# Setup and expert stage of a two-layer gated cross-attention kernel: constants by DMA, statistics first, routing in halves, results scattered by expert

## The chip, the cores and the metric

The kernel is one program on one core of a Trainium2 chip. It is judged by the device time of one execution, in microseconds (us); three executions of the kernel before took 3452.22, 3452.82 and 3453.23 us. The engines are named as in the profile: PE (TensorE matmuls), PEld (TensorE weight loads), DVE (VectorE), ACT (ScalarE), POOL (GpSimd) and SP (SyncE, which here only issues DMAs; its queue is SPq).

## The reference, cut to what matters

The residual `x` is 32 batches of 56 tokens of 256 features, 1792 tokens in all; the context is 32 batches of 1500 rows of 128.

```python
x = x + tanh(g_xattn[0]) * L0_xattn(layernorm(x), ctx, ...)   # 16 heads of 16, layer-normed q and k
x = x + tanh(g_ffn[0])   * L0_ffn(layernorm(x), ...)          # fp8-quantised gated FFN
x = x + tanh(g_xattn[1]) * L1_xattn(layernorm(x), ctx, ...)   # 16 heads of 128
x = x + tanh(g_ffn[1])   * L1_ffn(layernorm(x), ...)          # top-1 of 8 experts:

def L1_ffn(h):                       # h: 1792 tokens x 256
    capacity = 1792 // 8             # 224
    gates = softmax(h @ w_gate)
    e     = argmax(gates)            # one expert for each token
    place = number of earlier tokens with the same expert
    kept  = place < capacity         # later tokens get nothing
    y     = gelu(h @ w1[e]) @ w2[e]  # 256 -> 1024 -> 256
    return gates[e] * y * kept
```

The place of a token counts all tokens ahead of it, so the second half of the tokens needs the choices of the first half.

## The kernel before

Tokens lie in 16 tiles of 112 rows (`TT` = 112, `NT` = 16); the residual stays in SBUF in `resid` from the first load to the last store. The program is a row of blocks with a barrier of all engines at each border, every engine with its own list of instructions in each block: `setup`, `layer0_attention`, `ffn_prepare`, `ffn_run`, `layer1_attention`, `moe_route`, `moe_experts`, `moe_combine`. Waits are written by hand on semaphores; an engine runs its list in order. The two attentions and the FFN are loops over batches and tiles and take most of the time. The change touches the first block (and the first steps of the second) and the last three.

**setup.** SP issues the loads of x (two DMAs, L436 and L437) and then of the weights (the last are eight small pieces, `wo_par`, L444). POOL makes constants, issues 14 small loads, and then fills by memset the spare rows (partitions 96 to 127) of the two buffers `key_stack` (L499 to L505) and of `q_diag` (L500). DVE waits for the weights, takes the head means out of them (L515, L518, L522), makes `row_parity`, `bv_sum` and `bv_cols` (L525 to L531), and then does the layer norm of x (`norm.vector`): 16 statistics (L341), 16 aggregates (L344), variance plus epsilon (L346), an inverse root with ACT's help (L350 to L356), and 16 normalisations into `normed` (L359). PE transposes `normed` (L290), ACT and DVE copy the result from PSUM into `normed_t`, and eight groups of q follow (PE L589, L598; ACT L618 to L630; DVE L549 to L559). When four groups are ready (semaphore `q_read`), SP copies them by 12 DMAs from `q_hi` and `q_lo` into `q_stack` (L451), and again for the other four; the block ends when all 24 have landed.

**First steps of layer0_attention.** SP loads the context rows of batch 0 (`rows_raw`, three DMAs, L754, and `rows_d`, L758). PE clears a bank (L924) and transposes these rows (L837); keys, values and maxima of batch 0 follow from them, and then the loop over pairs of batches.

**moe_route.** Norm as above, PE transposes, 32 small matmuls for the router's logits (L2336), then one chain of small DVE instructions on all 16 tiles at once (L2376 to L2409) with an exponential by ACT and a count of earlier tokens by PE (L2343, L2345) between. It ends in the slot of each token, `put_i`. POOL then writes the 16 tiles of `normed` to `dispatch_scratch` in HBM by one indirect DMA each (L2325), ordered by expert; SP loads the weights of experts 0 and 1 meanwhile.

**moe_experts.** SP loads the dispatched rows back in one DMA (L2425), PE transposes all 16 tiles (L290), and a loop runs over the 8 experts: 224 rows through `w1` (L2458), ACT's gelu (L2487), `w2` (L2470), DVE's copy from PSUM (L2499), and SP's store to `expert_scratch` (L2430).

**moe_combine.** POOL gathers each tile's rows back from `expert_scratch` by 16 indirect DMAs (L2512); DVE adds them, weighted, to `resid` (L2520); SP stores the output in four DMAs (L2528).

Of the kernel before, what the change touches and what calls it, by code (L numbers as in the profile page):

```python
# [38 lines left out]
LN_EPS = 1e-5  # L39

# [130 lines left out]
class Chain:  # L171


    def __init__(self, eng, sem):
        self.eng, self.sem, self.n = eng, sem, 0

    def mark(self, ins):
        ins.then_inc(self.sem, 1)
        self.n += 1
        return self.n  # L180

    def settle(self):

        self.eng.wait_ge(self.sem, self.n)


class Kit:


    def __init__(self, nc, inputs, out):  # L190
        self.nc, self.i, self.out = nc, inputs, out
        self.keep = ExitStack()

# [21 lines left out]
def make_persistent(k):  # L215
    k.psum = k.keep.enter_context(k.nc.psum_tensor("psum", [P, 8 * BANK], F32))
    sb = lambda name, shape, dt=F32: k.sbuf(k.keep, name, shape, dt)
    k.resid = sb("resid", [TT, NT, D])
# [96 lines left out]
class Norm(Turner):  # L315
# [22 lines left out]
    def vector(self, v, chain):  # L338
        k = self.k
# [7 lines left out]

        v.wait_ge(self.stats, self.norms)
# [23 lines left out]
def layer0_memory(k, s):  # L372
# [24 lines left out]
    k.key_lo = sb("key_lo", [P, 2, 3, BANK], F16)  # L397
    with ExitStack() as tmp:
        k.wq = k.sbuf(tmp, "wq", [P, DK, D])
# [4 lines left out]
        k.q_lo = k.sbuf(tmp, "q_lo", [P, 2, TOK], F16)  # L404
# [7 lines left out]
    k.rows_d = sb("rows_d", [DCA, DC])  # L412
# [7 lines left out]

def setup(k):
# [4 lines left out]
     q_rstd, q_var, q_hat, q_done, vec, gates_rd, stacked, act_own, q_read) = k.sems(  # L426
        "ld_x", "ld_small", "ld_w", "consts", "pool_own", "w_ready", "pe_small", "small_ready",
        "q_full", "q_cen", "q_log", "q_rstd", "q_var", "q_hat", "q_done", "vec", "gates_rd",
        "stacked", "act_own", "q_read")
    GROUP = 4 * TT  # L430

    with nc.Block() as block:
        @block.sync
        def _(sp):
# [11 lines left out]

            for h in range(2):
                sp.wait_ge(q_read, 4 * (h + 1))
                for p in range(4):
                    for part, src in enumerate((k.q_hi, k.q_hi, k.q_lo)):  # L450
                        sp.dma_start(k.q_stack[32 * part:32 * part + 32, 4 * h + p, :],  # L451
                                     src[32 * p:32 * p + 32, h, :]).then_inc(stacked, 16)
            sp.wait_ge(stacked, 16 * 3 * HPAIRS)

        @block.gpsimd
        def _(g):
# [39 lines left out]

            for n in range(2):
# [3 lines left out]
                g.wait_ge(consts, 2 + 5 * n)  # L501
                g.memset(k.key_stack[n][PARTS:PARTS + 2, :, 2, SPAN0:BANK], UP * UP).then_inc(consts, 1)
                g.wait_ge(consts, 3 + 5 * n)
                g.memset(k.key_stack[n][PARTS:PARTS + 1, :, 2, SPAN0:BANK], 0.0).then_inc(consts, 1)
                g.memset(k.key_stack[n][PARTS:PARTS + 1, :, :, 0:SPAN0], UP * UP).then_inc(consts, 1)  # L505
            g.wait_ge(consts, 10)

        @block.vector
        def _(v):
            chain = Chain(v, vec)  # L510
# [22 lines left out]
            v.wait_ge(ld_x, 32)  # L533
            norm.vector(v, chain)

            v.wait_ge(ld_small, 16 * 14)
# [65 lines left out]
        def _(a):  # L602
# [7 lines left out]
            for n in range(9):  # L610
                if n < 8:
                    h, buf = n // 4, n % 2
                    a.wait_ge(q_full, n + 1)
                    if n >= 2:
# [3 lines left out]
                    a.activation(k.qtmp[:, buf, :], src, ACT.Identity, bias=k.bias_c[:, h:h + 1]  # L618
                                 ).then_inc(act_own, 1)
# [89 lines left out]
def layer0_attention(k):  # L709
    nc, i = k.nc, k.i  # L710
    (full, free_a, free_v, m_full, m_free, s_full, shift_done, exp_done, pv_done, rstd, khat, hi_done, lo_done,
     q_forms, dup_rows, row_ready, o_read, rs_own, att_ready, resid_done, loaded, consts) = k.sems(
# [3 lines left out]
             "row_ready", "o_read", "rs_own", "att_ready", "resid_done", "loaded", "consts")))  # L716
# [7 lines left out]
    CONSTS = 9  # L724
# [24 lines left out]
    with nc.Block() as block:  # L749
        @block.sync  # L750
        def _(sp):
            def load(batch):
                for b in range(3):
                    sp.dma_start(  # L754
                        k.rows_raw[:, 4 * b:4 * b + 4, :],
                        i["ctx"][bass.ds(batch, 1), b * STEP0:b * STEP0 + SPAN0, :].rearrange(
                            "o (c p) d -> p (o c) d", p=CH0)).then_inc(loaded, 16)
                sp.dma_start(k.rows_d[:, :],  # L758
# [356 lines left out]
        def _(g):  # L1115
# [52 lines left out]
            for h in range(2):  # L1168
                normalise(0, h)
# [1442 lines left out]
```

## Time and profile before

| what | us |
|---|---|
| median of three executions | 3452.82 |
| the profiled execution | 3454.71 |
| its span in the trace | 3453.0 |
| PE busy in the span | 2948.4 |
| DVE busy | 2307.1 |
| ACT busy | 2065.2 |
| POOL busy | 1276.2 |
| `setup` ends (first instruction of the next block) | 108.1 |
| `moe_route` begins | 3236.9 |
| first matmul of expert 0 | 3317.7 |
| first gather of `moe_combine` | 3426.0 |

Times in the trace count from the span's start; the execution itself is 1.7 us longer than its span. Where a time "to landing" is given for a DMA, it runs from the issue to the semaphore that tells of its end.

### The profile page before, as it was taken

The numbers are of one execution on the slowest core, as the hardware profiler recorded it, in microseconds if no ns is written. First come the engines' busy times: TensorE is split into PE (matmuls) and PEld (weight loads), VectorE is DVE, ScalarE is ACT, GpSimd is POOL, SyncE is SP. The second block draws the span as 40 slices with busy tenths as digits, with TensorE's granted clock in tenths as the row PEclk, the third lists the DMA queues.
The fourth block names the chain that finished last, engine by engine and source line by source line (L and its number), as shares of the span: only waits on it lengthen the run. The fifth ranks groups of instructions, "written<-read, shape, count | busy, mean of one in ns | idle before, by whom it ended". The sixth has DMA issues, their size and how long they took to land. (4 is left out here: it accounts for less than half of the span.)

```text
span 3453.0 us, 87862 instructions
## 1 busy us (share of the span) xinstructions
PE 2948.4 (85%) x34164; PEld 2090.5 (61%) x34164; DVE 2307.1 (67%) x3329; ACT 2065.2 (60%) x2759; POOL 1276.2 (37%) x706
## 2 busy tenths in 40 slices
PE   3599999999999999954388999999989999999666
PEld 1266666666666666632246777777767777777555
DVE  6366766766666667578866777777777777777401
ACT  1377777777777777622335666666666666666211
POOL 6123222222222232132403555555555555555211
PEclk9799999999999999966689999999999999999778
DMA  1333333333333333220023111111111111110233
GB/s 37 78 76 79 79 82 81 75 80 76 82 77 75 76 79 79 57 86 0 11 110 132 48 48 48 48 48 48 48 49 48 48 48 48 48 48 16 72 122 129
DMA packets 138188, 225.72 MB, mean 65 GB/s; under 512 B 22391, under 2 KB 98968, under 8 KB 136505
## 3 DMA queue, kind: packets, MB, share of 16 engines
q1 hardware_dynamic: 135257, 215.00, 21.7%
q8 instruction: 280, 4.59, 0.6%
q0 software_dynamic: 2528, 5.12, 0.5%
q14 instruction: 123, 1.01, 0.1%
HBM read 119.59 MB, written 22.21 MB: 41 GB/s over the span
## 5 line engine op out<-in xcount | busy, mean ns | idle before, releaser
L2233 POOL TENSOR_TENSOR probs_lo<-probs,probs_hi 125x896 f16<-125x896 f32 x384 | 734.1, 1912 | 749.9 <-ACT probs_hi L2067 749.9
L2061 ACT ACTIVATE probs<-shifted,mask_bias 125x896 f32<-125x896 f32 x384 | 400.1, 1042 | 494.1 <-DVE shifted L2108 489.2
L1043 DVE TENSOR_REDUCE maxima<-psum 112x1 f32<-112x496 f32 (+1 forms) x1024 | 510.1, 544 | 170.1 <-PE psum L822 166.5
L1147 POOL TENSOR_TENSOR kc<-kc,krs 128x1536 f32<-128x1536 f32 x64 | 220.3, 3442 | 745.3 <-ACT krs L980 745.3
L1968 PE MATMUL psum<-rows_hi,probs_hi 125*128 125x129 f16 x2688 | 478.0, 221 | 18.1 <-POOL probs_lo L2233 11.3
L2155 DVE CUSTOM_DVE_ANT_0 masked<-psum,bias_row 128x1500 bf16<-128x1500 f32 x224 | 385.3, 1720 | 144.2 <-PE psum L1925 133.8
L1972 PE MATMUL psum<-rows_hi,probs_lo 125*128 125x129 f16 x2688 | 476.6, 221 | 0.0
L1970 PE MATMUL psum<-rows_lo,probs_hi 125*128 125x128 f16 x2688 | 475.9, 220 | 0.0
L2108 DVE TENSOR_TENSOR shifted<-psum,shift 125x896 f32<-125x896 f32 x384 | 417.4, 1087 | 66.3 <-PE psum L1953 66.0
L996 ACT ACTIVATE probs<-psum 124x896 f32<-124x896 f32 x384 | 354.9, 924 | 134.3 <-PE psum L808 134.3
L2067 ACT ACTIVATE probs_hi<-shifted,mask_bias 125x896 f16<-125x896 f32 x384 | 394.3, 1027 | 0.0
L1953 PE MATMUL psum<-q_hi,ctx_hi 128*125 128x448 f16 x768 | 280.6, 365 | 48.8 <-DVE shifted L2108 33.5
L822 PE MATMUL psum<-key_hi,q_block 128*112 128x496 f16 (+1 forms) x768 | 280.2, 401 | 29.8 <-DVE maxima L1043 27.1
L1968 PEld LDWEIGHTS psum<-rows_hi,probs_hi 125*128 125x128 f16 x2688 | 262.9, 98 | 66.7 <-POOL probs_lo L2233 29.1
L808 PEld LDWEIGHTS psum<-q_diag,key_stack 128*124 128x124 f16 (+1 forms) x3328 | 241.1, 133 | 64.5 <-issue 28.4
L1970 PEld LDWEIGHTS psum<-rows_lo,probs_hi 125*128 125x128 f16 x2688 | 264.0, 98 | 20.4 <-issue 0.2
L1953 PE MATMUL psum<-q_hi,ctx_lo 128*125 128x448 f16 x768 | 271.5, 353 | 0.0
L1953 PE MATMUL psum<-q_lo,ctx_hi 128*125 128x448 f16 x768 | 271.4, 353 | 0.0
L1972 PEld LDWEIGHTS psum<-rows_hi,probs_lo 125*128 125x128 f16 x2688 | 262.7, 98 | 0.0
L808 PE MATMUL psum<-q_diag,key_stack 128*124 128x112 f16 (+1 forms) x3328 | 253.9, 220 | 8.1 <-ACT probs L996 4.4
L846 PE MATMUL psum<-ctx_t,wk 128*128 128x496 f32 x384 | 200.8, 607 | 14.6 <-ACT ksq L959 14.6
L1925 PE MATMUL psum<-ctx_hi,q_hi 128*128 128x500 f16 x672 | 180.9, 377 | 31.9 <-DVE resid L2165 24.0
(370 smaller groups left out, 5409.0 us busy)
## 6 DMA issues: line engine op xcount, KB each, us to landing
key_stack<-key_hi SPq DMA_DIRECT2D x512, 96.0 KB
key_stack<-key_lo SPq DMA_DIRECT2D x256, 96.0 KB
rows<-in_ctx_dram SPq DMA_DIRECT2D x32, 750.0 KB
bias_row<-bias_scratch SPq DMA_DIRECT2D x32, 750.0 KB, 4.0
rows_raw<-in_ctx_dram SPq DMA_DIRECT2D x96, 248.0 KB
w<-in_L_ffn_w_dram SPq DMA_DIRECT2D x16, 1024.0 KB, 7.5
q_hi_scratch<-q_stage_hi SPq DMA_DIRECT2D x4, 1792.0 KB, 5.7
q_lo_scratch<-q_stage_lo SPq DMA_DIRECT2D x4, 1792.0 KB, 10.1
```

Of the source, the lines that this page charges most:

```text
L808: last = pe.matmul(dst[:, (m % 4) * TT:(m % 4 + 1) * TT], k.key_stack[odd][:, m, b, cols], k.q_diag[odd][:, m, :, :], start=True, stop=True)
L996: a.activation(k.probs[j % 2][0:CH0, :, :], scores_bank((0, CH0)), ACT.Exp, scale=SCALE0 / (UP * UP)).then_inc(exp_done, 1)
L1043: last = v.tensor_reduce(k.maxima[:, m, c:c + 1], k.bank(maxima_bank(m, b), (0, TT), hi - lo, lo), AX.X, ALU.max)
L1953: last = pe.matmul(dst, ctx, q[odd][:, h * HALF:(h + 1) * HALF], start=(n == 0), stop=(n == 2))
L1968: pe.matmul(dst[:, t // 3, at:at + DC + 1], p_hi, rows_hi, start=(j == 0 and t % 3 == 0), stop=False, skip_group_check=True)
L1970: pe.matmul(dst[:, t // 3, at:at + DC], p_hi, rows_lo, start=False, stop=False, skip_group_check=True)
L1972: last = pe.matmul(dst[:, t // 3, at:at + DC + 1], p_lo, rows_hi, start=False, stop=(j == CHUNKS - 1), skip_group_check=True)
L2061: a.activation(k.probs[j % 2][0:CH1, :, :].rearrange("p h c -> p (h c)"), src, ACT.Exp, bias=bias, scale=SCALE1 / (UP * UP)).then_inc(p_do ...
L2067: a.activation(k.probs_hi[j % 3][:, :], src, ACT.Exp, bias=bias, scale=SCALE1 / (UP * UP)).then_inc(hi_done, 1)
L2108: v.tensor_tensor(k.shifted[j % 2][:, :, :], k.banks(S, 2, (0, CH1), HALF), k.shift1[odd][0:CH1, :].rearrange("p (h c) -> p h c", h=2), AL ...
L2155: v.tensor_tensor_reduce(k.masked[:, :, :], shared(3, (0, P), SPAN1), k.bias_row[:, :, :], 1.0, -3e38, ALU.add, ALU.max, k.max_f[:, m:m + ...
L2233: g.tensor_tensor(k.probs_lo[j % 3][:, :], k.probs[j % 2][0:CH1, :, :].rearrange("p h c -> p (h c)"), k.probs_hi[j % 3][:, :], ALU.subtrac ...
```

## The change

**setup.** The residual's buffer becomes `rows_all`, 260 columns for each row instead of 256 (`resid` is its first 256). DVE does the norm's statistics first, before the weights' means (`norm.vector` is cut into `statistics` and `rows`). POOL fills one row of 512 elements, `tail_row`, and SP copies it 24 times into each `key_stack` by DMA. SP issues the loads of batch 0's context rows in `setup`, between the two halves of the `q_stack` copies; the block no longer waits for these copies: POOL waits for them in the next block, before `diagonal`. The filling of `values_b` moves behind that wait.

**moe_route.** The logits are made transposed, 8 x 448 at a time, and turned back by PE; ACT alone copies from PSUM; the routing chain runs twice, on 8 tiles each, and POOL's scatter of the first 8 tiles starts after the first. What is scattered is the residual row itself with four more columns: mean, inverse deviation, weight (0 columns in an empty slot) and the token's number. SP stores the whole residual into the output first, and at the end of the block loads the slots in four DMAs.

**moe_experts.** DVE normalises the loaded rows; a quarter of the tiles is transposed ahead of expert 0 and the others behind experts 0, 2 and 4; the loop is written out. DVE adds the expert's result, weighted, to the residual rows in the slot, and POOL scatters them into the output by token number (out-of-range numbers, the empty slots, are dropped). `moe_combine` is gone.

```diff
@@ setup, SP
+            sp.wait_ge(consts, 4)
+            for n in range(2):
+                sp.dma_start(k.key_stack[n][PARTS:P, :, :, :].rearrange("p m b c -> p (m b) c"),
+                             k.tail_row[PARTS:P, :].unsqueeze(1).to_broadcast([P - PARTS, 3 * HPAIRS, BANK])
+                             ).then_inc(tails, 16)
             for h in range(2):
+                if h == 1:
+                    sp.wait_ge(q_full, 8)
+                    load_rows(k, sp, 0)
                 sp.wait_ge(q_read, 4 * (h + 1))
...
-            sp.wait_ge(stacked, 16 * 3 * HPAIRS)
+            sp.wait_ge(tails, 32)
@@ setup, POOL
+            g.memset(k.tail_row[PARTS:P, :], 0.0).then_inc(consts, 1)
...
             for n in range(2):
-                tail = k.key_stack[n][PARTS:P, :, :, :]
-                g.memset(tail, 0.0).then_inc(consts, 1)
...
-                g.memset(k.key_stack[n][PARTS:PARTS + 1, :, :, 0:SPAN0], UP * UP).then_inc(consts, 1)
@@ setup, DVE
+            v.wait_ge(ld_x, 32)
+            norm.statistics(v, chain)
             v.wait_ge(ld_w, 16 * (5 + HPAIRS))
...
-            v.wait_ge(ld_x, 32)
-            norm.vector(v, chain)
+            norm.rows(v, chain)
@@ layer0_attention
-            load(0)
             sp.wait_ge(full, ring.written("pro", 0, (0, "T", 2)))
-            load(1)
+            load_rows(k, sp, 1)
...
             blocks(0)
+            g.wait_ge(k.q_stacked, 16 * 3 * HPAIRS)
             diagonal(0, 0)
+            ones_columns(1)
@@ moe_route, SP
+            sp.dma_start(k.out.rearrange("(t b) s d -> (b s) t d", b=2), k.resid[:, :, :]).then_inc(k.out_kept, 16)
             for par in range(2):
                 load_expert(k, sp, par, par, k.w1_loaded, k.w2_loaded)
+            sp.wait_ge(scattered, 16 * NT)
+            for q in range(GROUPS):
+                sp.dma_start(k.slots[:, 4 * q:4 * q + 4, :], k.dispatch[q * GC:(q + 1) * GC, :].rearrange(
+                    "(t p) d -> p t d", p=TT)).then_inc(k.rows_in[q], 16)
@@ moe_route, POOL
             for t in range(NT):
+                if t % HALF_T == 0:
+                    g.wait_ge(indices, t // HALF_T + 1)
                 g.indirect_dma_start(k.dispatch, bass.IndirectOffsetOnAxis(ap=k.put_i[:, t:t + 1], axis=0),
-                                     k.normed[:, t, :], None).then_inc(scattered, 16)
-            g.wait_ge(scattered, 16 * NT)
+                                     k.rows_all[:, t, :], None).then_inc(scattered, 16)
@@ moe_experts
+        @block.gpsimd
+            for t in range(NT):
+                g.wait_ge(mixed, t + 1)
+                g.indirect_dma_start(rows, bass.IndirectOffsetOnAxis(ap=k.slots[:, t, TOKEN_AT:ROW].bitcast(I32),
+                                                                     axis=0),
+                                     k.slots[:, t, 0:D], None, bounds_check=TOK - 1, oob_is_err=False
+                                     ).then_inc(out_done, 16)
+    TURN_BEHIND = {0: 1, 2: 2, 4: 3}
...
+            for e in range(EXPERTS):
+                v.wait_ge(expert_done, e + 1)
+                for half in range(2):
+                    t = 2 * e + half
+                    v.scalar_tensor_tensor(out=k.slots[:, t, 0:D], in0=k.bank(4 + e % 2, (0, TT), D, half * D),
+                                           scalar=k.slots[:, t, WEIGHT_AT:WEIGHT_AT + 1], in1=k.slots[:, t, 0:D],
+                                           op0=ALU.mult, op1=ALU.add).then_inc(mixed, 1)
```

On POOL, at the end of its list in `setup`, stood before, behind the last of the small loads:

```order
L495 DMA gates_raw<-in_g_ffn_dram 1x2x1
L499 MEMSET key_stack 32x12288
L500 MEMSET q_diag 32x896
L502 MEMSET key_stack 2x8x16
L504 MEMSET key_stack 1x8x16
L505 MEMSET key_stack 1x24x496
L499 MEMSET key_stack 32x12288
```

and stands now:

```order
L525 DMA gates_raw<-in_g_ffn_dram 1x2x1
L527 MEMSET tail_row 32x512
L529 MEMSET tail_row 2x16
L531 MEMSET tail_row 1x16
L533 MEMSET tail_row 1x496
L536 MEMSET q_diag 32x896 x2
```

The wide memsets of both `key_stack` buffers (the second buffer's five repeat the first's) have left POOL's list.

On SP, from the last weights to the first instructions of the next block (behind the branch of L432), stood before:

```order
L444 DMA wo_par<-in_L_xattn_Wo_dram 16x2x256 x8
L451 DMA q_stack<-q_hi 32x1792 x2
L451 DMA q_stack<-q_lo 32x1792
L432 UNCONDITIONAL_BRANCH
L750 UNCONDITIONAL_BRANCH
L754 DMA rows_raw<-in_ctx_dram 124x4x128 x3
L758 DMA rows_d<-in_ctx_dram 16x128
```

where the two `q_stack` rows come eight times, and stands now, with the two `q_stack` rows four times on either side of the loads (shown once):

```order
L465 DMA wo_par<-in_L_xattn_Wo_dram 16x2x256 x8
L470 DMA key_stack<-tail_row 32x24x512 x2
L481 DMA q_stack<-q_hi 32x1792 x2
L481 DMA q_stack<-q_lo 32x1792
L434 DMA rows_raw<-in_ctx_dram 124x4x128 x3
L437 DMA rows_d<-in_ctx_dram 16x128
L453 UNCONDITIONAL_BRANCH
```

Two copies into `key_stack` came in behind the weights, and the four context loads moved from the next block's start to the middle of the `q_stack` copies.

On PE, from the start of `moe_route` through the first half's count, stood before (`normed` transposed whole, then the router, then the count):

```order
L290 MATMUL psum<-ident,normed 128x112 x32
L2336 MATMUL psum<-w_router,normed_t 112x8 x32
L2343 MATMUL psum<-chosen,earlier 112x128
L2345 MATMUL psum<-chosen,ones_tt 112x120
```

and stands now (`logits_t` is the transposed logits, turned back four tiles at a time):

```order
L2381 MATMUL psum<-ident,normed 128x112 x16
L2390 MATMUL psum<-normed_t,w_router 8x448 x2
L2381 MATMUL psum<-ident,normed 128x112 x8
L2398 MATMUL psum<-ident,logits_t 112x8 x4
L2407 MATMUL psum<-chosen,earlier 112x64
L2411 MATMUL psum<-chosen,ones_tt 112x56
```

Of the repeating rows one of each kind is shown: in full the order is 16 transposes, a wide pair, 8 transposes, a wide pair, 4 turns back, 8 transposes, a wide pair, 4 turns back (the first half's logits are ready here), a wide pair, 4 turns back, the first half's count, 4 turns back, the second half's count.

## Rows read from the trace of the kernel before

**Rows 1.** The page's first line: span and instructions.

```profile
span 3453.0 us, 87862 instructions
```

**Rows 2.** Chain that ended last, 3180 to 3460 us, shares of the span by line.

```profile
by line: POOL back L2512 4.7%; issue 1.8%; DMA back<-expert_scratch,get_i 1.0%; POOLq L2508 0.5%; DVE resid L2520 0.5%; DVEq L2508 0.1%; PEldq L2508 0.0%
```

**Rows 3.** Timeline of setup (start, duration in us, engine, line): DVE and POOL.

```profile
15.78 0.75 DVE L515 TENSOR_REDUCE wmean<-wq 128x16 f32<-128x256 f32 x2 [15.78 <-DMA wo_par<-in_L_xattn_Wo_dram]
...
17.21 5.52 DVE L518 TENSOR_SCALAR wmean<-wmean 128x64 f32<-128x64 f32 x1
...
24.56 19.84 DVE L531 COPY bv_cols<-bv_sum 128x224 f32<-128x224 f32 x1
33.94 10.33 POOL L499 MEMSET key_stack<- 32x12288 f16 x1
...
45.65 10.01 POOL L505 MEMSET key_stack<- 1x11904 f16 x1
...
50.86 4.83 DVE L346 TENSOR_SCALAR var_eps<-moments 112x16 f32<-112x16 f32 x1
...
57.13 5.26 DVE L359 TENSOR_SCALAR normed<-resid,moments,rstd 112x256 f32<-112x256 f32 x16
```

**Rows 4.** The loads of x into `resid`, from issue to landing.

```profile
DMA to landing us min/median/max: 6.1/7.6/9.1
```

**Rows 5.** Timeline of SP's queue: x's second load, then the first blocks' border.

```profile
1.26 0.55 SPq L437 DMA_DIRECT2D resid<-in_x_dram  x1
...
87.31 1.24 SPq L451 DMA_DIRECT2D q_stack<-q_hi  x2
...
105.49 0.59 SPq L451 DMA_DIRECT2D q_stack<-q_lo  x1
108.11 5.40 SPq L754 DMA_DIRECT2D rows_raw<-in_ctx_dram  x3
...
113.56 2.90 SPq L758 DMA_DIRECT2D rows_d<-in_ctx_dram  x1
```

**Rows 6.** Timeline of PE at the start of layer0_attention.

```profile
109.37 1.86 PE L924 MATMUL psum<-sums_t 128*128 128x448 f32 x2 [15.02 <-POOL values_d L1124]
...
119.99 2.74 PE L837 MATMUL psum<-ident,rows_raw 124*128 124x124 f32 x12 [8.76 <-DMA rows_d<-in_ctx_dram]
```

**Rows 7.** Timelines of moe_route: DVE, then POOL.

```profile
3247.61 5.26 DVE L359 TENSOR_SCALAR normed<-resid,moments,rstd 112x256 f32<-112x256 f32 x16
...
3269.66 0.29 DVE L2376 COPY logits<-psum 112x128 f32<-112x128 f32 x1 [12.22 <-PE psum L2336]
...
3276.11 0.17 DVE L2406 CAST put_i<-m_put 112x16 int32<-112x16 f32 x1
...
3277.30 1.08 POOL L2325 DMA_INDIRECT dispatch_scratch<-normed,put_i  x1 [39.36 <-DVE get_i L2407]
...
3296.14 0.94 POOL L2325 DMA_INDIRECT dispatch_scratch<-normed,put_i  x1 [0.30 <-issue]
```

**Rows 8.** Timelines of SP and PE at the start of moe_experts.

```profile
3300.47 0.36 SPq L2425 DMA_DIRECT2D normed<-dispatch_scratch  x1
...
3310.47 5.83 PE L290 MATMUL psum<-ident,normed 112*128 112x112 f32 x32 [36.12 <-DMA normed<-dispatch_scratch]
3317.66 6.32 PE L2458 MATMUL psum<-normed_t,w 128*128 x32 [1.37 <-DVE normed_t L306]
```

**Rows 9.** DMA issues from 3200 us on: the scatter, median us to landing.

```profile
dispatch_scratch<-normed,put_i POOLq DMA_INDIRECT x16, 2.5
```

**Rows 10.** Timeline of DVE: the copy behind expert 0 and behind expert 7.

```profile
3331.06 0.69 DVE L2499 COPY normed<-psum 112x512 f32 x1 [14.10 <-PE psum L2470]
...
3421.77 0.69 DVE L2499 COPY normed<-psum 112x512 f32 x1 [12.27 <-PE psum L2470]
```

**Rows 11.** Busy time by window: PE, PEld, DVE, ACT, POOL, then PEclk, DMA.

```profile
3314.00:3316.00 2.00, 2.00 (x14) 2.00 (x13) 1.00 (x2) 0.84 (x2) 0.00 (x0) 0.56 0.00 0
```

**Rows 12.** Timelines of moe_combine: DVE's additions beside POOL's gathers.

```profile
3432.43 1.67 DVE L2520 SCALAR_TENSOR_TENSOR resid<-back,m_w,resid 112x256 f32<-112x256 f32 x4 [9.96 <-DMA back<-expert_scratch,get_i]
...
3433.43 1.08 POOL L2512 DMA_INDIRECT back<-expert_scratch,get_i  x1 [0.30 <-issue]
```

More of the change, by code:

```diff
@@ L338, in vector, with statistics @@
     def vector(self, v, chain):
+        self.statistics(v, chain)
+        self.rows(v, chain)
+    def statistics(self, v, chain):
         k = self.k
@@ L751, in _ @@
         def _(sp):
[L752 to L758, printed above, removed]
-                             i["ctx"][bass.ds(batch, 1), MAIN:KEYS, :].rearrange("o p d -> p (o d)")
-                             ).then_inc(loaded, 16)
             def stack(nb, nxt):
@@ L2348, in _, with turn @@
-            last.then_inc(counted, 1)
+            def turn(g):
+                if g >= 2:
+                    pe.wait_ge(copied, C0 + DK * (g - 1))
+                for t in range(4 * g, 4 * g + 4):
+                    norm.wait_tiles(pe, t + 1)
+                    for c in range(DK):
+                        last = pe.transpose(turned_bank(g, c)[:, (t % 4) * TT:(t % 4 + 1) * TT],
+                                            k.normed[:, t, c * P:(c + 1) * P], k.ident[0:TT, 0:TT])
+                last.then_inc(turned, 1)
@@ new lines, in count @@
+            def count(h):
+                pe.wait_ge(chosen, h + 1)
+                first = h * HALF_T
+                counts = counts_bank(h)
+                pe.matmul(counts, k.earlier[:, :], k.chosen[:, first:first + HALF_T, :], start=True, stop=False,
+                          skip_group_check=True)
+                for t in range(first + HALF_T - 1):
+                    to = max(t + 1, first)
+                    last = pe.matmul(counts[:, (to - first) * EXPERTS:], k.ones_tt[:, :],
+                                     k.chosen[:, t:t + 1, :].to_broadcast([TT, first + HALF_T - to, EXPERTS]),
+                                     start=False, stop=(t == first + HALF_T - 2), skip_group_check=True)
+                last.then_inc(counted, 1)
@@ L2355, in _, with copy, read_wide @@
-            a.activation(k.e_gates[:, :, :], k.logits[:, :, :], ACT.Exp).then_inc(exp_done, 1)
+            def copy(g):
+                a.wait_ge(turned, T0 + g + 1)
+                for c in range(DK):
+                    a.activation(k.normed_t[:, c, g * GC:(g + 1) * GC], turned_bank(g, c), ACT.Identity
+                                 ).then_inc(copied, 1)
+            def read_wide(g):
+                a.wait_ge(wide_full, g + 1)
+                a.activation(k.logits_t[:, g, :], wide_bank(g), ACT.Identity).then_inc(wide_read, 1)
@@ L2357, in _, with exps @@
+            def exps(h):
+                a.wait_ge(shifted, h + 1)
+                half = slice(h * HALF_T, (h + 1) * HALF_T)
+                a.activation(k.e_gates[:, half, :], k.logits[:, half, :], ACT.Exp).then_inc(exp_done, 1)
+            norm.scalar(a)
+            copy(0)
+            copy(1)
+            read_wide(0)
+            copy(2)
+            read_wide(1)
+            copy(3)
+            read_wide(2)
+            read_wide(3)
+            exps(0)
+            exps(1)
         @block.vector
```

430 lines of the change are left out of this document (225 added, 205 removed).

## The prediction

> **What bounds the kernel now.** I read the page first, then the chain of waits, then the timelines of the first 120 and the last 220 us. The span is 3453.0 us [rows 1], of which PE works 85%. But PE's work is nearly all in the attentions and the FFN, between about 120 and 3237 us, and there the order of instructions stays as it is. So the change can act only through the ends, and the question is what sets the pace there. At the far end it is a row of transfers: the chain goes back through POOL's gathers, 4.7% of the span with 1.8% issue and 1.0% of DMA [rows 2]; PE has been done for 30 us. In setup it is DVE. There the reader should look at three instructions that are far too long for their size: L518 takes 5.52 us for 64 columns, L531 19.84 us for 224, L346 4.83 us for 16, while L359 needs 5.26/16 = 0.33 us for 256 columns [rows 3]. L531 ends at 44.40, and POOL's memset of the second `key_stack` (L499) at 44.27; L346 ends at 55.69, and POOL's L505 at 55.66. Ends that coincide to about 0.1 us in both places tell me that DVE stands still until a wide memset of POOL ends.
>
> **Setup.** The four wide memsets (10.33 and 10.01 us, twice) go. What is left behind POOL's small loads are memsets of at most 32 x 896, done by about 17 us. DVE's list now begins with the statistics. A load of x lands at most 9.1 us after its issue [rows 4], and the last is issued at 1.26 [rows 5], so x is there at 10.4; the statistics take 50.86 - 44.40 = 6.5 us [rows 3], to 16.9, with L346 short to 17.1. The weights have landed by then (15.78). L515 takes 17.21 - 15.78 = 1.4, L518 0.2 instead of 5.52, L522 to L529 24.56 - 22.73 = 1.8, L531 0.3: 20.8. From L346 to the first normalisation lie 57.13 - 55.69 = 1.4 us, of which ACT's root was a part and is ready early now: about 1.0. So `normed` begins at about 22.0 instead of 57.13: **-35.1**. Behind it the same instructions follow to the first four groups of q. Before, SP's first copies started at 87.31, so now at 52.2.
>
> From there SP alone sets the end of the block. Twelve copies cost 7.5 us (four times 1.24 + 0.62): 59.8. The four context loads cost 5.40 + 2.90, with gaps 8.4 [rows 5]: 68.2. The wait ahead of them is for PE's last group, finished before at about 89 and now at 54, so it costs nothing. Twelve copies more: 75.7, and the border 0.4: 76.1. The landing of the copies, 108.11 - 106.08 = 2.0 us with the border, is no longer waited for. PE's clearing L924 ends 111.23 - 108.11 = 3.1 us into the block, so at 79.2; the context rows have landed (before, 119.99 - 116.46 = 3.5 us after their last issue [rows 5, 6], now at 71.7). So L837 begins at 79.2 instead of 119.99: **-40**, rounded for the two copies of `tail_row` that now also stand in SP's queue. They are issued before 52 us and so before the queue matters. If SP's second half of copies waited until the rows landed, it would be -37; if PE's clock came up sooner, -42. The new wait on POOL (`q_stacked`) has `diagonal` and the normalisation behind it; the last copy lands at about 77.7, before PE has transposed anything, so it delays nothing.
>
> The Trainium skill speaks to this place ("SBUF — State Buffer", section "Who interferes with whom"): DVE and GpSimd share one pair of ports, a DVE copy or tensor_scalar may take both ports, and who holds the pair blocks the other for a whole instruction. The trace agrees in setup: L531 and L346 are such instructions and end with the memsets [rows 3]. By the same rule POOL's scatters of the first half would now stand against DVE's chain for the second, which speaks against the change; that is a rival below.
>
> **moe_route.** Times here are in the old trace's clock, without setup's 40 us. DVE's normalisation begins as before (3247.61, [rows 7]) give or take 0.4. Before, PE transposed everything, then made 32 logits, and DVE had them at 3269.66. Now the first half's logits stand behind four turns of 8 transposes (5.83/4 = 1.46 us each [rows 8]), three wide pairs and two turns back. A wide pair is two matmuls of 448 columns. A w1 matmul of 224 columns takes 6.32/32 = 0.198 us [rows 8]; twice the columns, two matmuls, and the low clock, which is where a PE that has been idle begins (the same transposes later in the kernel took 1.46 at it), make 0.198 x 2 x 2 x 2 = 1.6. A turn back is 4 small matmuls, 0.73. Together 5.8 + 4.8 + 1.5 = 12.1; with the first tile normalised by about 3248.6, the logits are there at 3260.7 (bounds: -2.4 with the wide pairs at the full clock, +2 if ACT's copies hold PE up). On ACT the first exponential stands behind its copy of the last wide pair: 1.6. The chain took 3276.28 - 3269.66 = 6.6 us for 16 tiles; for 8 tiles most of it is fixed cost, and I take 5.2 (bounds 4.5 and 6.6). The indices of the first half are ready at 3267.5, and POOL starts 1.0 later, as before (3276.28 to 3277.30): 3268.5, **-8.8**.
>
> POOL's 16 scatters are (3296.14 - 3277.30)/15 = 1.256 us apart. The second half's indices, one more chain of 5.2 behind the first, are ready at 3272.7 and needed at 3268.5 + 8 x 1.256 = 3278.5, so they cover themselves with 5.8 us to spare. The last scatter starts at 3287.3 and lands 2.5 us later [rows 9]: 3289.8. SP itself waits for it and issues the loads, with no block border between (before, 4.3 us lay between the last scatter and L2425 [rows 7, 8]). One load of everything took 3310.47 - 3300.47 = 10.0 to land and be used; a quarter must lie between the 2.5 of a scatter and that, and I take 4.4: 3294.2. Normalising 4 tiles on DVE, 8 transposes and ACT's copies are 0.4 + 1.5 + 1.4: expert 0 begins at 3297.5 instead of 3317.66: **-20.1**. The weights of experts 0 and 1, and the store of the residual that DVE's writes of the slots wait for, are issued earlier in the block and have at least 30 us.
>
> **moe_experts.** From expert 0's first matmul to its copy are 3331.06 - 3317.66 = 13.4 us, and seven periods 3421.77 - 3331.06 = 90.7 [rows 10]. PE's granted clock was 0.56 between 3314 and 3316 [rows 11]: the lower of its two levels (1.2 and 2.4 GHz) until shortly before 3316, some 5.4 us after the transposes began. Now only a quarter of the transposes, 1.5 us, is worked off ahead of expert 0, so that it meets the low clock for about 4 us; half speed for 4 us costs 2 (bounds 0 and 3). The other three quarters are turned behind experts 0, 2 and 4; 8 transposes take 0.182 x 8 / 2 = 0.73 us at the full clock: 2.2. So expert 7 ends at 3297.5 + 13.4 + 2 + 90.7 + 2.2 = 3405.8 instead of 3421.77: **-16**.
>
> Before, 31.2 us lie between there and the end. Now come two additions (1.67/4 = 0.42 each [rows 12]), up to 1.0 of POOL's lag, a second scatter 1.26 later, 2.5 to land, and 0.3: 5.5. The end is at 3411.3: -41.7. The output scatters of earlier experts lie under PE's 13 us a piece.
>
> **The sum** is 40 + 41.7 = 82. Against the profile's own execution, 3454.71, that is 3372.7; the median of the runs shown, 3452.82, lies 1.9 below it, so 3371 (the span, 3453.0 less 82, would read 3371.0 too).
>
> **The rivals.** *POOL against DVE in routing.* For it: setup's stalls. Against it: a gather that began beside DVE's additions took 1.08 [rows 12], where a scatter with DVE idle took 0.94 [rows 7]: 0.14 more, 1 us over eight. Were each of the second chain's 14 instructions to wait for a scatter of 0.94, its indices would come at 3286, 7 us late, and the end with them: 3379. The rule of the Trainium skill named above ("SBUF — State Buffer") asks for this loss where POOL comes first; the rows bear out a seventh of it, so its sum would be 3379 and theirs 3371 to 3372. *SP is the bound.* The context loads stand ahead of the second copies; with 124 partitions they are the slowest issues of the queue (1.8 and 2.9 us). Should the copies behind them start only when the rows have landed, 3.5 to 5.5 us are lost: 3376. *PE's clock.* If PE keeps the full clock in routing or into expert 0, 5 us more are gained: 3366. *The memsets are not what holds DVE*, but a load is: then the 35 us remain, 40 becomes 5.7 (loads earlier, no landing, no border), and the time is 3406. Against it stand the coinciding ends. *Slower.* The two copies into `key_stack` move 1536 pieces of 1 KB; `rows_raw`'s 1504 pieces of 512 B landed within about 12 us of their first issue [rows 5, 6]. The block waits for them; they are issued at about 15 and needed at 76. Each us that they land after 76 is lost, and at 158, that is 143 us of transfer, twelve times the nearest row, the gain is gone; at 165 the time is 3460. Nothing in the trace comes near that.
>
> **How the numbers follow.** The forecast case has 0.62, with 3363 to 3379 as its own range (setup 37 to 42, the logits -2.4 to +2, the quarter load 2.5 to 10). Contention has 0.10, SP 0.12, the clock 0.10, DVE's other stall 0.03, the slower case 0.03. The range 3361 to 3383 takes in the first four cases but for their edges. A measurement tells 0.2%, 7 us, from no change: faster 0.96, same 0.01, slower 0.03, since only the last case does not end well below 3446.
>
> **What would show it.** In the profile after: the copy into `bv_cols` at some 0.3 us and `normed` near 22; the first context transposes near 79; the first scatter 48 us earlier than 3277 and the scatters still 1.26 apart; expert 0 near 3257; 13 us for each expert; some 5.5 us from the last expert's addition to the end. Wrong would be: DVE instructions of several us beside POOL's scatters; SP waiting behind the `key_stack` copies; PE waiting for slots between experts; output scatters far over 1.26 us apart, for 16 of them at 11 us would fill the experts' stretch.

## The result and the profile after

The changed kernel took 3368.04 us (median of four executions, 3367.64 to 3371.09) against 3452.52 for the kernel before beside it: a ratio of 0.9757, 95% interval 0.974 to 0.9774. The forecast was 3371, with a range of 3361 to 3383, from the case given the largest chance. The profiled execution took 3368.33, with a span of 3366.6: 86.4 us less than [rows 1], where 82 had been worked out.

First DVE in setup (timeline: start, duration, engine, line; what ended the wait in brackets), against [rows 3]:

```profile
10.49 5.33 DVE L348 BATCH_NORM_STATS2 bn<-rows_all 112x6 f32<-112x256 f32 x16 [10.49 <-DMA rows_all<-in_x_dram]
...
17.06 0.17 DVE L353 TENSOR_SCALAR var_eps<-moments 112x16 f32<-112x16 f32 x1
...
18.57 0.20 DVE L550 TENSOR_SCALAR wmean<-wmean 128x64 f32<-128x64 f32 x1
...
20.59 0.28 DVE L563 COPY bv_cols<-bv_sum 128x224 f32<-128x224 f32 x1
...
21.62 5.26 DVE L368 TENSOR_SCALAR normed<-rows_all,moments,rstd 112x256 f32<-112x256 f32 x16
```

The three instructions that had taken 5.52, 19.84 and 4.83 us take 0.20, 0.28 and 0.17. `normed` begins at 21.62; the forecast was 22.0. Then SP's queue and PE, to the first steps of the next block, against [rows 5, 6]:

```profile
47.58 1.20 SPq L481 DMA_DIRECT2D q_stack<-q_hi  x2
...
56.43 5.06 SPq L434 DMA_DIRECT2D rows_raw<-in_ctx_dram  x3
61.53 3.03 SPq L437 DMA_DIRECT2D rows_d<-in_ctx_dram  x1
64.61 1.15 SPq L481 DMA_DIRECT2D q_stack<-q_hi  x2
...
71.55 0.59 SPq L481 DMA_DIRECT2D q_stack<-q_lo  x1
```

```profile
24.09 3.25 PE L293 MATMUL psum<-ident,normed 112*128 112x112 f32 x16
28.10 1.73 PE L293 MATMUL psum<-ident,normed 112*128 112x112 f32 x16 [0.76 <-DVE normed_t L309]
30.59 3.25 PE L619 MATMUL psum<-normed_t,wq 128*128 128x448 f32 x8 [0.76 <-ACT normed_t L302]
...
75.29 2.69 PE L856 MATMUL psum<-ident,rows_raw 124*128 124x124 f32 x12
```

SP is never still from 47.58 to 72.1, so its queue does set the border. But it starts 4.6 us earlier than forecast (52.2). The reader should look at the second half of the transposes, 16 in 1.73 us, where the first 16 took 3.25: PE nearly doubles its pace between them. In the kernel before, the second half and the eight matmuls of q behind it were slower:

```profile
63.61 3.22 PE L290 MATMUL psum<-ident,normed 112*128 112x112 f32 x16 [2.76 <-DVE normed_t L306]
67.60 5.96 PE L589 MATMUL psum<-normed_t,wq 128*128 128x448 f32 x8 [0.76 <-ACT normed_t L299]
```

That is 1.5 and 2.7 us more, together the 4.2 by which 25.96 us from `normed` to the first copy differ from 30.18.

At the far end, in `moe_route`, DVE and POOL, against [rows 7]:

```profile
3192.44 5.32 DVE L348 BATCH_NORM_STATS2 bn<-rows_all 112x6 f32<-112x256 f32 x16
...
3214.44 0.23 DVE L2479 TENSOR_REDUCE m_max<-psum 112x8 f32<-112x64 f32 x1 [7.30 <-PE psum L2398]
...
3220.43 0.17 DVE L2507 CAST put_i<-m_put 112x8 int32<-112x8 f32 x1
...
3225.72 0.17 DVE L2507 CAST put_i<-m_put 112x8 int32<-112x8 f32 x1
```

```profile
3221.51 1.07 POOL L2370 DMA_INDIRECT dispatch_scratch<-rows_all,put_i  x1 [29.15 <-DVE put_i L2507]
...
3240.32 0.94 POOL L2370 DMA_INDIRECT dispatch_scratch<-rows_all,put_i  x1 [0.30 <-issue]
```

The statistics begin 45.7 us earlier than before (3238.15), the first scatter 55.8: routing itself gives 10.1. The second chain, from 3220.51 to 3225.9, lies under the first eight scatters, which stay 1.25 us apart on average. Behind them the chain of waits (start, duration, what it was) reads:

```profile
3240.32 2.56 DMA dispatch_scratch<-rows_all,put_i
3242.90 4.25 DMA slots<-dispatch_scratch
3247.17 0.42 DVE normed L2615
...
3250.62 9.06 PE psum L2572 x32
...
3267.36 6.07 PE psum L2572 x32
...
3362.24 0.94 POOL out_dram L2546
```

From the last scatter's issue to expert 0 everything is a landing or a short step. Expert 0's first 32 matmuls take 9.06 us and expert 1's 6.07: the granted clock is 0.50 there until 3256 (its windows stand with the experiments). Then PE alone is the chain, until the last two scatters; 4.4 us lie between the last one's issue (3362.24) and the end.

### The profile page after: what moved, and what is told of

Its sections match the earlier page's. It is cut to its first block and busy times, and to the rows that moved or that the text cites. A ratio compares the mean times of both kernels' runs of the same rounds, so it can differ in the third digit from the quotient of the medians.

```text
span 3366.6 us, 87635 instructions
## 1 busy us (share of the span) xinstructions
PE 2940.7 (87%) x34140; PEld 2078.0 (62%) x34140; DVE 2275.2 (68%) x3352; ACT 2070.9 (62%) x2772; POOL 1237.7 (37%) x703
```

## The experiments

Twelve kernels, in three lots; each lot ran with the kernel before beside it, whose medians were 3452.94 (first four), 3452.52 (next four) and 3454.01 (last four). The base for all medians is the changed kernel, run again in the second lot; traces are set against the profile after, with its span of 3366.6, unless another is named.

**unchanged.** 

> The changed kernel itself once more, as the base for the other kernels that run beside it. All theories: 3368, within 3.

 Measured: 3369.66 (3365.57 to 3371.28), ratio 0.9762 (0.9749 to 0.9776). Single executions lie 6 us apart, so a median within 2 or 3 of another says little by itself; below the trace decides then.

**memsets_back: the constants by memset again.**

```diff
@@ setup, SP
-            for n in range(2):
-                sp.dma_start(k.key_stack[n][PARTS:P, :, :, :].rearrange("p m b c -> p (m b) c"),
...
@@ setup, POOL
-            g.memset(k.tail_row[PARTS:P, :], 0.0).then_inc(consts, 1)
...
             for n in range(2):
-                g.wait_ge(consts, 4 + n)
+                tail = k.key_stack[n][PARTS:P, :, :, :]
+                g.memset(tail, 0.0).then_inc(consts, 1)
...
```

> The changed kernel with one part undone: POOL fills the spare rows of both key_stack buffers by wide memsets again, and the two copies of tail_row by SP are gone. If DVE stands still while a wide memset of POOL runs, the stalls come back although the statistics are done first: L353 ends with the first memset at about 22.6 us, the scaling of the means (L550) near 44.3, the copy into bv_cols (L563) near 55.7, normed begins near 56.6 instead of 21.62, and the time is 35 us longer, about 3403. If the order (statistics first) is what saved most of it, normed begins between 30 and 45 and the time is 3378 to 3391. If the memsets were not the cause, 3368.

 Measured: 3403.95, ratio 0.9854 (0.9838 to 0.987): 34 us slower than the base. DVE, then POOL:

```profile
17.75 4.95 DVE L353 TENSOR_SCALAR var_eps<-moments 112x16 f32<-112x16 f32 x1
...
22.84 0.70 DVE L543 TENSOR_SCALAR wmean<-wmean 128x64 f32<-128x64 f32 x1
...
25.37 19.01 DVE L556 COPY bv_cols<-bv_sum 128x224 f32<-128x224 f32 x1
...
45.44 15.04 DVE L368 TENSOR_SCALAR normed<-rows_all,moments,rstd 112x256 f32<-112x256 f32 x16
```

```profile
12.34 10.33 POOL L522 MEMSET key_stack<- 32x12288 f16 x1
...
33.91 10.33 POOL L522 MEMSET key_stack<- 32x12288 f16 x1
...
45.62 10.19 POOL L528 MEMSET key_stack<- 1x11904 f16 x1
```

The stalls are back, on other instructions: L353 ends at 22.70, the first memset at 22.67; L556 at 44.38, the third wide one at 44.24; the normalisations, 5.26 us in the base, take 15.04 and cannot finish before the last memset does, at 55.81. The time is the one forecast, the path only in part: I had the scaling of the means (L543) stall too and `normed` begin at 56.6. It slipped through in 0.70, `normed` began at 45.44 and stood still inside. What counts for the end is when the last wide memset ends. With the memsets there, statistics first saves little: `normed` ends at 60.48 and the first copy into `q_stack` starts at 85.34, against 62.39 and 87.31 before the change.

**stats_behind: the statistics behind the means.**

```diff
-            v.wait_ge(ld_x, 32)
-            norm.statistics(v, chain)
             v.wait_ge(ld_w, 16 * (5 + HPAIRS))
...
+            v.wait_ge(ld_x, 32)
+            norm.statistics(v, chain)
             norm.rows(v, chain)
```

> The changed kernel with DVE's statistics behind the means again, as before the change; everything else stays. If DVE's list sets the pace in setup, the means begin at 15.8 when the weights have landed, take 3.7, the statistics 6.7, the wait for ACT's root and the newton step 1.4: normed begins at 27.6 instead of 21.62, +6.0; PE then also pauses between the bias products and the transposes, which can cost up to 4.2 more: 3374 to 3378. If something else (SP's queue, the weights' landing) covers it, at most +1: 3368 to 3369.

 Measured: 3376.78, ratio 0.9776 (0.976 to 0.9793), 7 more than the base. `normed` begins 6.7 us later:

```profile
28.33 5.26 DVE L368 TENSOR_SCALAR normed<-rows_all,moments,rstd 112x256 f32<-112x256 f32 x16
```

So DVE's list is the pace of setup once the memsets are gone, and the order of the statistics is worth about 7 of setup's 40. The first theory holds.

**loads_behind: the context loads in the next block again.**

```diff
@@ setup, SP
-                if h == 1:
-                    sp.wait_ge(q_full, 8)
-                    load_rows(k, sp, 0)
@@ layer0_attention
+            load_rows(k, sp, 0)
             sp.wait_ge(full, ring.written("pro", 0, (0, "T", 2)))
```

> The changed kernel with the context loads of batch 0 at the start of the next block again; the copies into q_stack still aren't waited for by the block. If SP's queue sets the end of setup whatever its order, then the second half of the copies runs from 58.8 to 66.3, the loads behind the border from 66.5 to 74.9, and the rows land 3.5 later: the first transposes at 78.4 instead of 75.29, +3, about 3371. If the early loads by themselves were worth the 8 to 12 us that before showed between the border and the transposes, 3376 to 3380.

 Measured: 3377.88 (3374.03 to 3380.77), ratio 0.9783 (0.9767 to 0.98). PE of the profiled execution:

```profile
28.05 3.22 PE L293 MATMUL psum<-ident,normed 112*128 112x112 f32 x16 [0.76 <-DVE normed_t L309]
32.04 5.18 PE L616 MATMUL psum<-normed_t,wq 128*128 128x448 f32 x8 [0.76 <-ACT normed_t L302]
...
81.89 2.74 PE L854 MATMUL psum<-ident,rows_raw 124*128 124x124 f32 x12 [8.82 <-DMA rows_d<-in_ctx_dram]
```

From the first copy into `q_stack` (50.96) to the first transposes are 30.9 us, in the two profiles of the changed kernel 27.7 and 27.5: +3.3, as the first theory has it. (In the six other runs that leave this part of setup alone it is 26.5 to 27.4, which makes it +3.5 to +4.4.) But the copies themselves begin 3.4 later, although nothing ahead of them was changed: this time PE stayed slow through the second transposes and into q. The median, +8, is nearer the second theory. I take the 3.3 to 4.4 as the edit's own price, since it is counted from the first copy on and so leaves PE's pace ahead of it out. The profiled execution, 3374.03, is the fastest of the four; what the rest of the median is made of stays open.

**one_route: no scatter before both halves are routed.**

```diff
-                    g.wait_ge(indices, t // HALF_T + 1)
+                    g.wait_ge(indices, 2)
```

> The changed kernel with one wait changed: POOL waits for the indices of both halves ahead of its first scatter. If the row of scatters is what the end waits for, the first starts at about 3226.8 instead of 3221.51 of the trace and all behind it shifts: +5.3, about 3373. If scatters and DVE's second chain took time from each other in the changed kernel (the shared ports), the second chain gets shorter and part of the 5.3 comes back: +3 to +4.5. If the halves were worth nothing, 3368.

 Measured: 3373.16, ratio 0.9762 (0.9746 to 0.9779). The median is 3.5 above the base's, and the ratios don't tell the two apart; by time alone it would fit the second theory as well. In the trace the first scatter begins 34.31 us behind the start of the statistics, in the base 29.07: +5.24, and the span is 5.3 longer. The second chain's instructions have the same durations to 0.1 us in sum, so in the changed kernel DVE and POOL took next to nothing from each other: by the trace the first theory holds. Of the 10.1 us that routing gives, the halves are 5.2.

**stack_behind: half of the copies behind the border.**

```diff
@@ setup, SP
...
+            sp.wait_ge(q_read, 4)
+            stack_q(k, sp, 0)
+            sp.wait_ge(q_full, 8)
+            load_rows(k, sp, 0)
@@ layer0_attention
+            stack_q(k, sp, 1)
             sp.wait_ge(full, ring.written("pro", 0, (0, "T", 2)))
```

> The changed kernel with the second half of the copies into q_stack issued behind the border, ahead of the loads of batch 1; the loads of batch 0 stay ahead of the border. If SP's queue sets the border, SP reaches it at 64.6 instead of 72.1, the first transposes begin at 67.7 instead of 75.29, and the time is 7.6 shorter, about 3360.5. If the copies are then late for POOL's diagonal, or the loads of batch 1 (issued 1.7 later against the transposes) hold the next steps up, -3 to -6: 3362 to 3365.

 Measured: 3362.68 (3360.84 to 3366.2), ratio 0.9741 (0.9728 to 0.9755), 7.0 less than the base beside it. PE, then POOL:

```profile
71.64 2.74 PE L859 MATMUL psum<-ident,rows_raw 124*128 124x124 f32 x12 [1.11 <-DMA rows_d<-in_ctx_dram]
```

```profile
78.35 1.68 POOL L1155 TENSOR_TENSOR q_diag<-q_stack,row_parity 96x896 f16<-96x896 f16 x1 [7.94 <-DMA q_stack<-q_lo]
...
84.45 3.43 POOL L1172 TENSOR_TENSOR kc<-kc,krs 128x1536 f32<-128x1536 f32 x1 [4.05 <-ACT krs L1002]
```

From the first copy to the transposes are 20.3 us instead of 27.5. `diagonal` now waits for the copies, and the normalisation behind it then waits 4 us for ACT in any case; from the first context transposes to the last statistics are 3117.1 us, as many as in the profile after, so the new wait costs nothing that shows. SP's queue was the bound of setup.

**warm_pe, both, shorter_warm: keeping PE busy.** Matmuls whose result nobody reads, where PE is idle; `both` and `shorter_warm` hold stack_behind as well, and 24 such matmuls in setup (not shown): ahead of the bias products in `both`, right behind the landing of x in `shorter_warm`.

```diff
+            def warm(n, bank):
+                for _ in range(n):
+                    pe.matmul(k.bank(bank, (0, P), P), k.ident[:, :], k.ident[:, :], start=True, stop=True)
...
             pe.wait_ge(ld, 16)
+            warm(60, 7)
             turn(0)
...
             count(1)
+            pe.wait_ge(scattered, 16 * NT)
+            warm(10, 5)
...
```

In `shorter_warm` the 60 and 10 are 38 and 4; 12 more stand ahead of expert 0, in `shorter_warm` 4.

> The changed kernel with matmuls of ident by ident, whose result nobody reads, in stretches in which PE is idle: 60 at the start of moe_route, 10 behind the last scatter's landing and 12 at the start of moe_experts. If the low clock costs what the trace of the changed kernel shows (32 w1 matmuls of expert 0 in 9.06 us instead of 6.23, the first wide pairs 3.07 instead of 1.67, transposes 1.73 instead of 0.93), then 2.3 come back in routing and 3.4 at expert 0: about 3362. If routing waits for DVE's normalisation and ACT's copies in any case, only expert 0 gains: 3365. If what PE did just before does not matter, 3368 or a little more.

 Measured: 3371.8 (ratio 0.9768, 0.9755 to 0.9781), 2 more than the base, which is not a difference. PE:

```profile
3195.58 13.67 PE L2377 MATMUL psum<-ident 128*128 128x128 f32 x120 [2.96 <-DMA w_router<-in_L_ffn_w_gate_dram]
3209.09 1.70 PE L2385 MATMUL psum<-ident,normed 112*128 112x112 f32 x16
...
3256.84 6.29 PE L2581 MATMUL psum<-normed_t,w 128*128 128x224 f32 x32 [1.16 <-ACT normed_t L2604]
```

The pace is there: 1.70 and 6.29 us where the changed kernel took 3.22 and 9.06. But the 60 matmuls end 4.6 us after `normed` began (3204.60), and the ten, at the low clock (granted 0.50 from 3247 to 3251), take 4.64 us and hold the border up. What was gained was spent ahead of it.

> The two kernels beside this one together, and 24 more such matmuls in setup, behind the weights' landing and ahead of the bias products. Adding up: 7.6 + 5.7, and about 1 for the first transposes in setup: 14 less than the changed kernel, about 3354. If the clock in setup is up in time without them: 13 less. If gains ahead of the attentions are lost in them: 3360.

 Measured: 3363.57 (ratio 0.974, 0.9727 to 0.9754): stack_behind's gain and nothing more, for the same reason; in setup the bias products came at 27.02 instead of 21.02.

> The kernel stack_behind with fewer unread matmuls, placed so that they end before PE is needed: 24 behind the landing of x in setup (PE is idle there until 17.8), 38 at the start of moe_route (0.23 us each at the full clock: 8.7 instead of 13.7 us), 4 and 4 around the border of moe_experts. If the first attempts lost only because PE was still busy with them (turns begun 4.4 us late, the border 2.6 us late, the bias products 5.7 late), 2.3 in routing, about 3 at expert 0 and 2 to 4 in setup are gained against stack_behind: 3353 to 3356. If the clock doesn't rise in time or falls again in the pauses that are left, 3360 to 3363.

 Measured: 3360.36 (3358.99 to 3364.63), ratio 0.9736 (0.9723 to 0.975): the fastest version, 9 below the base, of which stack_behind is 7; from stack_behind itself (3362.68) it can't be told by time. In the trace the way from the statistics to the first half's indices fell from 27.99 to 25.96 us, the 2 us expected in routing. At expert 0 the clock was still at its lower level, and the first 32 matmuls took 8.51. PE, and the windows in routing and there (busy time of PE, PEld, DVE, ACT, POOL with counts, then granted clock, DMA share, GB/s):

```profile
3186.55 8.75 PE L2383 MATMUL psum<-ident 128*128 128x128 f32 x76 [3.12 <-DMA w_router<-in_L_ffn_w_gate_dram]
...
3241.93 8.51 PE L2587 MATMUL psum<-normed_t,w 128*128 128x224 f32 x32 [1.16 <-ACT normed_t L2610]
```

```profile
3198.00:3202.00 4.00, 4.00 (x19) 1.56 (x19) 2.69 (x9) 2.68 (x6) 0.00 (x0) 1.00 0.96 347
...
3244.00:3246.00 2.00, 2.00 (x7) 1.82 (x6) 0.75 (x3) 0.54 (x1) 0.00 (x0) 0.50 0.00 0
```

The same windows of the changed kernel, in routing and at expert 0, stood at 0.50:

```profile
3200.00:3208.00 8.00, 5.55 (x20) 3.28 (x20) 5.95 (x20) 2.89 (x6) 0.00 (x0) 0.50 1.00 314
3246.00:3256.00 10.00, 7.11 (x23) 6.32 (x24) 5.52 (x16) 2.05 (x4) 0.00 (x0) 0.50 0.62 137
```

**all_quarters: DVE waits for all four loads of the slots.**

```diff
-                if t % 4 == 0:
-                    v.wait_ge(k.rows_in[t // 4], 16)
+                if t == 0:
+                    for q in range(GROUPS):
+                        v.wait_ge(k.rows_in[q], 16)
```

> The changed kernel, but DVE waits for all four quarters of the slots before it normalises the first. The fourth quarter's normalisation began at 3252.44 in the trace of the changed kernel and the first at 3247.17. If expert 0 waits for the first quarter's landing, it begins 5 us later and the time is about 3373. If PE's low clock or the weights set expert 0's end, less than 2 are lost.

 Measured: 3374.96, ratio 0.9774 (0.9759 to 0.9789), 5.3 more than the base. DVE's first normalisation begins 59.83 us behind the statistics instead of 54.73. The quarter's landing is on the path, and waiting for one quarter in place of all four is worth 5 us.

**scatter_last: all output scatters at the end.**

```diff
-                g.wait_ge(mixed, t + 1)
+                g.wait_ge(mixed, NT)
```

> The changed kernel, but POOL waits for the last expert's result before it scatters anything into the output. If the scatters under the experts cost nothing there and 16 of them at 1.25 us stand at the end in their place, the span grows by 14 x 1.25 = 17.5, to about 3384. If the scatters slowed the experts (weights' loads, DVE's additions), part comes back: 3375 to 3380.

 One execution: span 3384.8, 18.2 more. The last expert's addition begins 167.34 us behind the statistics, in the base 167.26: the fourteen scatters under the experts cost nothing there.

**copies_beside: large copies beside the scatters.**

```diff
+            for n in range(4):
+                chain.mark(v.tensor_copy(k.normed[:, :, :], k.resid[:, :, :]))
+                chain.settle()
```

> The changed kernel with four copies of the residual rows into normed (112 x 4096 each) on DVE behind the second routing chain, beside POOL's scatters; nobody reads the result. If a DVE copy locks POOL out of writing an indirect DMA's descriptors, scatters beside the copies take the copy's length (2 to 4 us) instead of 0.94, and the last scatter and the end come 5 to 15 us later: 3373 to 3383. If the two don't meet, scatters stay 1.25 apart and the time is 3368.

 One execution: span 3374.7, 8.1 more. DVE, then POOL:

```profile
3226.72 9.27 DVE L2518 COPY normed<-rows_all 112x4096 f32<-112x4096 f32 x4
```

```profile
3226.32 2.81 POOL L2370 DMA_INDIRECT dispatch_scratch<-rows_all,put_i  x1 [0.30 <-issue]
3229.43 4.35 POOL L2370 DMA_INDIRECT dispatch_scratch<-rows_all,put_i  x1 [0.30 <-issue]
3234.09 2.72 POOL L2370 DMA_INDIRECT dispatch_scratch<-rows_all,put_i  x1 [0.30 <-issue]
```

The copies run through at 2.3 us each; three scatters beside them take 9.88 us instead of 2.82, and the row of scatters is 7.1 longer. The rule weighed ahead of the result (the Trainium skill, "SBUF — State Buffer", section "Who interferes with whom": a DVE copy can shut GpSimd out of writing a DMA's descriptors) agrees with these rows. It did not bite in the changed kernel, where DVE's instructions beside the scatters last 0.16 to 0.26 us.

## Why the prediction was right

| step | forecast | profile after |
|---|---|---|
| `normed` begins | 22.0 | 21.62 |
| first copy into `q_stack` | 52.2 | 47.58 |
| first context transposes | 79.2 (-40) | 75.29 (-44.7) |
| between the ends | 0 | -1.0 |
| statistics to the first scatter, against before | -8.8 | -10.1 |
| last scatter's landing | 2.5 | 2.6 |
| first quarter's load | 4.4 | 4.3 |
| expert 0 begins, against before | -20.1 | -21.3 |
| expert 0 to its result | 15.4 | 16.0 |
| expert 0's result to expert 7's | 92.9 | 93.1 |
| last result to the end | 5.5 | 6.9 |
| span | 3371.0 | 3366.6 |

**The stall and its cause** held: coinciding ends pointed to the memsets, and memsets_back brings 34 us back. The runs show that the memsets hold DVE up; by what means, they do not separate. stats_behind puts the other part, 7 us, on the order of DVE's list. **SP's queue as the bound** held (stack_behind, loads_behind); the rival in which the copies wait for the rows' landing did not occur, since the second half's first copy was issued at 64.61, right behind the loads. (The prediction lays the slow issue of the context loads to 124 partitions; the slowest, `rows_d` with 2.90 and 3.03 us, has 16.)

**The mis-sized term** is the sentence that the same instructions follow behind `normed` as before: 30.2 us were carried over, and 25.96 is what they took. This is what the rival with PE's clock was for (-5, 3366), but it was looked for in routing and at expert 0, and in setup only behind the border (-42). In setup it is PE's pace ahead of the copies that differs, and it differs between executions of the same instructions: from `normed` to the first copy were 25.95 to 25.97 us in three of the profiled executions (after, one_route, scatter_last), 27.45 in two (unchanged, all_quarters) and 29.1 to 29.6 in four (loads_behind, stack_behind, warm_pe, copies_beside). So up to 4 us of the 86 in the profile are the luck of that execution; 3369.66, the median of the second lot, is 1.3 off the forecast. The 1.0 between the ends lies within what the other runs show for that stretch (3116.1 to 3117.8 us from the first context transposes to the last statistics, one 3113.9; before 3118.2).

**Routing** gave 10.1 for 8.8. The logits were there 22.0 us behind the statistics' start, against 31.5 before; the chain took 6.2 for the first half. That the logits came so near the forecast is luck, for two errors cancel there. PE, in the profile after:

```profile
3205.60 3.07 PE L2390 MATMUL psum<-normed_t,w_router 128*8 128x448 f32 x4
...
3209.52 1.67 PE L2390 MATMUL psum<-normed_t,w_router 128*8 128x448 f32 x4
```

A wide pair of two fp32 matmuls stands in the trace as four, and the `x32` of w1 from which its price was taken are 16 matmuls (8 times 2 in the kernel). So 0.198 us was half a matmul's, and the 1.6 that was meant for the low clock is the price at the full one: 3.07 and 1.67 were measured. The clock was forecast low throughout, but read 0.97 from 3208 to 3215, so only the first of the three pairs cost double, and the transposes and turns back took 5.2 and 0.8 us instead of 5.8 and 1.5. No run undoes the transposed logits or puts `moe_combine` back; their shares are read from the two traces. **The experts** are nearly exact, the low clock at expert 0 included: the first 32 matmuls cost 2.8 more than at the full clock, for 2. **The end** is 1.4 longer than forecast: the last output scatter needs 4.4 from its issue to the end, where I took the dispatch scatter's 2.5 and 0.3.

**The rival of DVE against POOL** was priced at 8 us and cost 0.1; copies_beside shows that the mechanism exists and takes 7 us where the DVE instructions are long. The price itself was too high: it had 14 instructions of the second chain wait, but of its 24 only six are copies (one of them a cast) or tensor_scalars, the kinds that the prediction names. At 0.94 each they are 5.6 us, within the 5.8 that it had to spare.

## What to carry to other kernels

An instruction far too long for its size, whose end coincides with another engine's, is probably waiting and not working; add such stalls up before anything else, and when the cause is taken away, ask which queue is the next bound (here SP's, where only the place of twelve copies was worth another 7 us). A row of small indirect transfers cost its count times its spacing (1.25 us) here, ahead of the experts and behind them: what pays is to begin it earlier and to let its tail lie under work. Where PE started from idle it ran at half pace at first (routing, expert 0); unread matmuls that kept it busy gained 2 us in routing, where they were over when the work came, and nothing where they were not.

## What the runs showed of the hardware

- The granted clock in the windows does not show the pace at the very start of an execution. In the profile after it reads 1.00 in setup until PE falls idle at 54 us, and so it does in loads_behind, and yet the same 16 transposes took 3.22 us in one execution and 1.73 in another, the same eight matmuls 5.18 or 3.25. That the slow pace is the lower clock shows in shorter_warm, where the reading had fallen ahead of the transposes (windows, as above):

```profile
21.00:31.00 10.00, 8.79 (x37) 6.66 (x36) 7.72 (x25) 1.76 (x4) 0.00 (x0) 0.50 0.39 65
32.00:36.00 4.00, 4.00 (x12) 1.91 (x11) 0.00 (x0) 2.27 (x5) 0.00 (x0) 1.00 0.01 4
```

In the first of these windows both halves of the transposes took 3.25 and 3.22; the eight matmuls of q, from 31.60 on, took 3.25. For the executions that read 1.00 from the start, the same durations make it the clock by inference.
- The clock does not simply follow the work just before. In shorter_warm PE was busy from 10.13 to 18.5 us, mostly with unread matmuls, and stood still for 2.0 us ahead of the bias products; the clock then read 0.50 through both halves of the transposes. In warm_pe, 2.96 us after the end of the attention, 120 matmuls ran at full pace from their start (0.114 us each, granted 1.00); 20 behind 18.7 us of idling took 0.23 each (granted 0.50).
- Beside a POOL memset of 10 us a DVE copy stood still for up to two of them in a row (19.01 and 19.84 us), while beside POOL's indirect DMAs it is DVE that runs through and POOL that waits (2.7 to 4.4 us instead of 0.94, in copies_beside).
